# A two-layer graph network on one core: turns by 32x32 squares on the vector engine in place of matmul transposes

## The edit

Three kinds of turn (the first sweep's new features, both turns of the second sweep's rows but for the last row, and the turn of the output rows but for the last) are done by VectorE as 16 instructions, each of which transposes the 32x32 squares of 32 partitions x 128 elements; in the first sweep they read the product from PSUM and write `cat`. The ScalarE copies that fed or drained those turns go. Where `scale_tiles` of row 6 stood ahead of the count of block (5, 7), it stands behind it; `biased` is kept for all rows in `cat` and in `centred`, and filled earlier.

```diff
+            def turn_squares(dst, src, sem):
+                for q in range(4):
+                    for b in range(4):
+                        nc.vector.transpose(dst(q, b), src(b, q)).then_inc(sem, 1)
+            def squares(buf):
+                return lambda b, q: buf[b * SQ:(b + 1) * SQ, :].rearrange("p (m q n) -> p q m n", q=4, n=SQ)[:, q]
...
+            def x1_tiles(row):
+                dve.wait_ge(prod_done, NB + row + 1)
+                def tiles(q, b):
+                    kept = cat[q * SQ:(q + 1) * SQ, row * KT:(row + 1) * KT, F:2 * F]
+                    return kept.rearrange("p (m hf) f -> p hf m f", hf=2)[:, b // 2, :, b % 2 * SQ:(b % 2 + 1) * SQ]
+                halves = [squares(turned), squares(prod)]
+                turn_squares(tiles, lambda b, q: halves[b // 2](b, q), cat_kept)
...
@@ y_and_norm
+                if r == LAST:
+                    x2 = by_half(turned[:, :])
+                    dve.wait_ge(turned_done, NB + 1)
+                else:
+                    x2 = by_half(square[:, :])
+                    dve.wait_ge(act_ready, NB + q + 1)
+                    turn_squares(squares(square), squares(act_t), x2_turned)
+                    dve.wait_ge(x2_turned, SQUARES * q)
...
                 nc.vector.tensor_scalar(node[:, :], centred[:, :], 0.0, None, ALU.max).then_inc(h_ready, 1)
+                if r < LAST:
+                    dve.wait_ge(h_ready, NB + q + 1)
+                    turn_squares(squares(feat_t), squares(node), h2_turned)
...
@@ finish
-                dve.wait_ge(turned_done, 4 * NB + r + 1)
+                dve.wait_ge(column_added, COLUMN[(1, r, 0)] + 1)
...
+                turn_squares(squares(feat_t), squares(partial[:, r, :]), out_turned)
+                dve.wait_ge(out_turned, SQUARES * (r + 1))
...
@@ the vector engine's program
+                    if i == 1:
+                        x1_tiles(row - 1)
                     if i == 2:
                         keep_agg2(row - 1)
...
+            x1_tiles(LAST)
             x2_sum(LAST)
...
             take_counts(LAST - 1)
+            count((1, LAST - 2, LAST))
             scale_tiles(LAST - 1)
-            count((1, LAST - 2, LAST))
             take_column(LAST, LAST)
...
@@ the scalar engine's program
-                nc.scalar.copy(feat_t[0:F, :], turned[0:F, :]).then_inc(feat_kept, 1)
                 nc.scalar.copy(partial[F:P, row, :], turned[F:P, :]).then_inc(self_kept, 1)
-                nc.scalar.copy(feat_t[F:P, :], prod[F:P, :]).then_inc(feat_kept, 1)
                 nc.scalar.copy(partial[0:F, row, :], prod[0:F, :]).then_inc(self_kept, 1)
-                act.wait_ge(turned_done, NB + row + 1)
-                nc.scalar.copy(cat_part(row, F), by_tile(turned)).then_inc(cat_kept, 1)
```

More of the change, by code:

```diff
@@ L22 @@
 TILES = (0, F)
+SQ = 32
+SQUARES = 16
 EARLY = {1: [(2, 0), (3, 0)], 2: [(3, 1), (4, 0), (4, 1)], 3: [(4, 2), (5, 0), (5, 1), (5, 2)]}
@@ L130, in gnn_program @@
         square = pre
-        biased = [node, centred]
         total = sb("total", [P, KT])
@@ L190, in gnn_program @@
         out_step = sem("out_step")
+        out_turned = sem("out_turned")
+        x2_turned = sem("x2_turned")
+        h2_turned = sem("h2_turned")
         bias_added = sem("bias_added")
@@ L206, in cat_part, with biased @@
             return cat[:, col * KT:(col + 1) * KT, lo:lo + F]
+        def biased(r):
+            return cat_part(r, 0) if r > 0 else by_tile(centred)
         def by_half(buf):
@@ L314, in x1_products @@
                 pe.wait_ge(act_ready, row + 1)
-                pe.wait_ge(cat_kept, NB + row)
+                pe.wait_ge(cat_kept, NB + SQUARES * row)
                 pe.wait_ge(self_kept, NB + 2 * row)
+                if row == 0:
+                    pe.wait_ge(feat_kept, NB)
                 nc.tensor.matmul(turned[:, :], w1[0:F, :], act_t[0:F, :], start=True, stop=True, skip_group_check=True)
@@ L319, in x1_products, with x2_turn, h2_turn @@
                                  skip_group_check=True).then_inc(prod_done, 1)
[L321 to L324, removed]
             def own_part(row):
-                pe.wait_ge(cat_kept, NB + row + 1)
+                pe.wait_ge(cat_kept, NB + SQUARES * (row + 1))
                 stream((0, row, row), second(banks[row % 3], row == 0))
                 owned[row] = pairs[0]
[L331 to L334, removed]
+            def x2_turn():
+                pe.wait_ge(act_ready, NB + 1)
+                pe.wait_ge(cat_kept, NB + SQUARES * NB)
+                pe.wait_ge(self_kept, 3 * NB)
                 turn(act_t)
-            def h2_turn(r):
-                pe.wait_ge(h_ready, 2 * NB - r)
+            def h2_turn():
+                pe.wait_ge(h_ready, NB + 1)
+                pe.wait_ge(y_ready, 2)
                 turn(node)
@@ L343, in g2_product @@
                     pe.wait_ge(w3_in, 2 * 16)
-                pe.wait_ge(feat_kept, 4 * NB - r)
+                    pe.wait_ge(feat_kept, NB + 1)
+                else:
+                    pe.wait_ge(h2_turned, SQUARES * (LAST - r))
                 if r < LAST:
@@ L360, in down_column @@
                 column_end[(down, col)] = pairs[0]
[L362 to L366, removed]
             def last_column():
@@ L380, in last_column @@
                     for c in range(PAIRS):
-                        if part == 0 and c == 1:
-                            out_turn(LAST - 1)
                         if part == 1 and c == 2:
-                            pe.wait_ge(out_step, 3 * LAST - 2)
                             turn_part(0)
@@ L430, in _ @@
                     if i == 0:
[L431 to L434, removed]
+                        stream((0, r, col), emit, {2: lambda: x1_products(row - 1)})
                         if row < 3:
@@ L437, in _ @@
                     elif i == 1 and row > 2:
-                        stream((0, r, col), emit, {1: lambda: x1_turn(row - 1)})
+                        stream((0, r, col), emit)
                         own_part(row - 1)
@@ L444, in _ @@
             stream((0, LAST, LAST - 2), second(banks[LAST % 3]), {2: lambda: x1_products(LAST)})
-            stream((0, LAST, LAST - 1), second(banks[LAST % 3]), {1: lambda: x1_turn(LAST)})
+            stream((0, LAST, LAST - 1), second(banks[LAST % 3]))
             own_part(LAST)
@@ L449, in _ @@
             pe.wait_ge(agg2_kept, 2 * LAST)
-            stream((1, LAST - 1, LAST), second(one, True), {2: lambda: x2_turn(LAST)})
+            stream((1, LAST - 1, LAST), second(one, True), {2: x2_turn})
             stream((1, LAST - 2, LAST), second(two, True),
-                   {1: lambda: h2_turn(LAST), 2: lambda: g2_product(LAST)})
+                   {1: h2_turn, 2: lambda: g2_product(LAST)})
             g2_kept(LAST)
@@ L455, in _ @@
             summed[LAST - 1] = pairs[0]
-            stream((1, LAST - 2, LAST), first(two, True), {3: lambda: x2_turn(LAST - 1)})
+            stream((1, LAST - 2, LAST), first(two, True))
             down_column(LAST, LAST, {1: lambda: counts(LAST - 1)})
@@ L459, in _ @@
             stream((1, LAST - 3, LAST), both(one, True),
-                   {0: lambda: h2_turn(LAST - 1), 1: lambda: g2_product(LAST - 1)})
+                   {1: lambda: g2_product(LAST - 1)})
             g2_kept(LAST - 1)
@@ L463, in _ @@
             summed[LAST - 2] = pairs[0]
-            down_column(LAST - 1, LAST - 1, {1: lambda: counts(LAST - 2), 3: lambda: x2_turn(LAST - 2)})
+            down_column(LAST - 1, LAST - 1, {1: lambda: counts(LAST - 2)})
             down_column(LAST, LAST - 1)
             stream((1, LAST - 3, LAST - 1), both(one),
-                   {0: lambda: h2_turn(LAST - 2), 1: lambda: g2_product(LAST - 2)})
+                   {1: lambda: g2_product(LAST - 2)})
             g2_kept(LAST - 2)
@@ L475, in _ @@
                     if i == 0 and r > 1:
-                        stream((1, row, col), both(pair, True), {2: lambda: x2_turn(r), 3: lambda: counts(r)})
+                        stream((1, row, col), both(pair, True), {3: lambda: counts(r)})
                     elif i == 1 and r > 1:
-                        stream((1, row, col), both(pair), {1: lambda: h2_turn(r), 2: lambda: g2_product(r)})
+                        stream((1, row, col), both(pair), {2: lambda: g2_product(r)})
                     elif col > row:
@@ L488, in _ @@
                         if (row, col) == (2, 2):
-                            between = {1: lambda: counts(1), 3: lambda: x2_turn(1)}
+                            between = {1: lambda: counts(1)}
                         if (row, col) == (4, 2):
-                            between = {1: lambda: h2_turn(1), 3: lambda: g2_product(1)}
+                            between = {3: lambda: g2_product(1)}
                         if (row, col) == (5, 1):
-                            between = {2: lambda: x2_turn(0), 3: lambda: counts(0)}
-                        if (row, col) == (6, 1):
```

(62 more changed lines are left out.)

## The computation

```python
deg = jnp.maximum((adj != 0).astype(jnp.float32).sum(-1), 1.0) ** (-0.5)
h = jnp.maximum(_layernorm(x), 0.0)
u = h
for k in range(2):                                   # layer 0
    u = jnp.tanh(jnp.concatenate([adj @ u, u], axis=1) @ W0[k])
x = x + u
h = jnp.maximum(_layernorm(x), 0.0)
out = x + jax.nn.relu((h - deg[:, None] * (adj @ h)) @ W1 + b)
```

## Baseline

| | |
|---|---|
| median of 3 runs | 1421.11 us (1420.63 to 1421.57) |
| profiled execution | 1420.06 us, its span 1418.2 us |
| TensorE matmul busy | 1390.1 us (98%) |
| VectorE busy | 767.2 us (54%) |
| ScalarE busy | 67.4 us (5%) |
| GpSimd busy | 41.3 us (3%) |
| moved by DMA | 542.30 MB, mean 382 GB/s |

### Profiler output for the unedited kernel

The page is one execution under the profiler, slowest core; times in us unless marked ns, Lnnn a source line. Parts: engine busy times, 40 slices in busy tenths (PEclk is TensorE's granted clock), DMA queues, the critical chain, the costliest instruction groups (busy, mean ns, idle before and its releaser), DMA issues.

```text
span 1418.2 us, 15813 instructions
## 1 busy us (share of the span) xinstructions
PE 1390.1 (98%) x6784; PEld 478.2 (34%) x6784; DVE 767.2 (54%) x778; ACT 67.4 (5%) x111; POOL 41.3 (3%) x25
## 2 busy tenths in 40 slices
PE   6989999999999999999999989999999999999998
PEld 2423333333333333333333333333333333333333
DVE  5223533635915385965946766828458424745234
ACT  1110000000000000000001000000000000000000
POOL 2100000000000000000001000000000000000020
PEclk9999999999999999999999989999999999999999
DMA  9999999999988996965976698989989999999998
GB/s 370 420 421 421 421 421 422 421 420 421 421 374 358 411 414 275 421 254 206 421 304 255 273 422 343 414 357 387 396 347 414 394 420 421 421 421 421 421 421 331
DMA packets 77157, 542.30 MB, mean 382 GB/s; under 512 B 9376, under 2 KB 9632, under 8 KB 11552
## 3 DMA queue, kind: packets, MB, share of 16 engines
q1 hardware_dynamic: 76176, 541.10, 92.5%
q10 hardware_dynamic: 912, 0.20, 0.1%
HBM read 539.16 MB, written 2.10 MB: 382 GB/s over the span
## 4 chain that ended last, share of the span: by engine, by line
PE 86%; DVE 7%; DMA 6%; issue 1%; ACT 0%; POOL 0%; DVEq 0%; POOLq 0%
PE acc L225 54%; PE side L225 28%; DVE tally L538 6%; DMA ring<-in_adj 6%; PE turned L273 1%; PE prod L279 1%; PE turned L317 1%; PE side L306 1%; PE acc L393 0%; DMA xres<-in_x 0%; PE prod L289 0%; POOL rstd L824 0%; DVE pre L552 0%; ACT tally_bf L796 0%; DVE partial L560 0%
## 5 line engine op out<-in xcount | busy, mean ns | idle before, releaser
L225 PE MATMUL acc<-ring,cat 128*64 128x512 f32 x4192 | 917.1, 594 | 4.2 <-DMA ring<-in_adj 3.6
L538 DVE SCALAR_TENSOR_TENSOR tally<-ring,tally 128x1024 uint8<-128x1024 f32 x504 | 617.1, 1225 | 76.3 <-DMA ring<-in_adj 45.9
L225 PEld LDWEIGHTS acc<-ring,cat 128*64 128x64 f32 x4192 | 297.3, 137 | 587.0 <-issue 575.7
L225 PE MATMUL side<-ring,cat 128*64 128x512 f32 x1920 | 423.8, 596 | 0.9 <-DMA ring<-in_adj 0.9
L225 PEld LDWEIGHTS side<-ring,cat 128*64 128x64 f32 x1920 | 136.6, 138 | 268.9 <-issue 265.0
L613 DVE TENSOR_TENSOR partial<-partial,side 128x512 f32<-128x512 f32 x34 | 23.3, 686 | 167.3 <-PE side L225 167.3
L824 POOL TENSOR_TENSOR rstd<-var,minus_half 128x8 f32<-128x8 f32 x16 | 29.9, 1867 | 1307.7 <-DVE var L595 1265.8
L572 DVE TENSOR_TENSOR pre<-acc,partial 64x512 f32<-64x512 f32 x16 | 11.0, 689 | 82.1 <-PE acc L225 81.8
L560 DVE TENSOR_TENSOR partial<-acc,partial 64x512 f32<-64x512 f32 x10 | 6.9, 689 | 87.2 <-PE acc L225 87.0
L535 DVE TENSOR_SCALAR tally<-ring 128x1024 uint8<-128x1024 f32 x8 | 5.6, 694 | 66.5 <-DMA ring<-in_adj 66.4
L781 ACT ACTIVATE act_t<-pre 128x512 f32<-128x512 f32 x8 | 5.0, 629 | 571.5 <-DVE pre L552 571.5
(11 more groups left out here) (68 smaller groups left out, 210.9 us busy)
## 6 DMA issues: line engine op xcount, KB each, us to landing
ring<-in_adj SPq DMA_DIRECT2D x512, 1024.0 KB, 16.5
xres<-in_x SPq DMA_DIRECT2D x8, 256.0 KB, 15.7
out<-xres SPq DMA_DIRECT2D x7, 256.0 KB, 17.4
out<-xres SPq DMA_DIRECT2D x2, 128.0 KB, 1.8
w<-in_w ACTq DMA_DIRECT2D x6, 16.0 KB, 8.8
w<-in_w ACTq DMA_DIRECT2D x2, 32.0 KB, 6.9
bias<-in_b ACTq DMA_DIRECT2D x1, 32.0 KB, 11.7
```

The lines of the kernel that those rows point to most:

```text
L225: return nc.tensor.matmul(out, weights, ring[:, n % RING, s, half * HALF:(half + 1) * HALF], start=start, stop=False, skip_group_check=True)
L538: nc.vector.scalar_tensor_tensor(out=tally[:, row], in0=tile_in, scalar=0.0, in1=tally[:, row], op0=ALU.not_equal, op1=ALU.add).then_inc(c ...
```

## Expected

TensorE was taken to bound the kernel from about 196 to 788 us, VectorE to 820, unbroken transfers at 421 GB/s from 1150. Some 17 us gained by 1150, about 1 us given back at the tail: 1405 us, range 1398 to 1416.

## Measured

New time over old: 1.0244, so slower.

The change makes the kernel slower: 1456.37 us median (1453.15 to 1456.92) against 1421.22, ratio 1.0244 (95% interval 1.0231 to 1.0257). The profiled execution took 1456.47 us, its span 1454.6.

What follows compares the result with a forecast made beforehand.

Steps and rivals of the forecast that it cites:

- Moving a block's count ahead of a scaling: Second sweep, row 6: a 10.24 us count fills VectorE's 9.68 us wait; TensorE resumes 10 us earlier, clock gives about 2.
- A square costs 0.22 us, a turn 3.5 us: VectorE's transposes: a 128-element square estimated at 0.22 us from longer instructions and overlap in a row, 3.5 us a turn.
- The turns of rows 5 to 2 leave TensorE and give 4.8 us: Second sweep: 8 turns of rows 5 to 2 taken off TensorE save 4.8 us by 1150 us.
- Six turns of the first sweep count in full, 3.6 us: First sweep: of 8 turns off TensorE, six before 730 us count, 3.6 us; the first two are hidden by transfers.
- The tail loses about 1 us: End of the kernel: about 1 us is given back, as squares of the last but one row delay the last additions.
- The strongest way to slower: Square 0.5 us, turn 8 us: tallies end no earlier, columns and products wait for tiles; near 1430 us; slower: 0.06.

## Afterwards

### Why the forecast of 1405 us was wrong

The prediction gave 1405 us, range 1398 to 1416; it came out at 1456.37, on the other side. The main cause: squares in the second sweep put two turns of 5.31 us on VectorE between a row's sum and everything that TensorE waits for behind it. They cost 34.9 us (1443.29 us with second-sweep and first-sweep squares, 1408.39 with first-sweep squares alone, the output turned by matmuls in both). Of the loss, 26.0 us hung on one 0.16 us copy: moved ahead of three counts in three rows, it brought the changed kernel to 1430.41 us. The squares of the output rows cost another 13.1 us.

How little room there was shows in row 4 of the second sweep, for one. VectorE before the change, from the row's sum to the read of its degree counts:

```profile
865.33 1.41 DVE L572 TENSOR_TENSOR pre<-acc,partial 64x512 f32<-64x512 f32 x2 [7.48 <-PE acc L225]
...
884.66 0.16 DVE L544 COPY degree<-prod 128x8 f32<-128x8 f32 x1
```

TensorE's product before the change, which overwrites the PSUM bank of those counts:

```profile
887.47 1.04 PE L279 MATMUL prod<-w,feat_t 128*64 128x128 f32 x16
```

The same row's sum in the kernel after:

```profile
858.35 1.41 DVE L589 TENSOR_TENSOR pre<-acc,partial 64x512 f32<-64x512 f32 x2 [3.92 <-PE acc L232]
```

Point by point:

- *Moving a block's count ahead of a scaling fills a wait, ends a 7.46 us stall and gives back about 2 us by the clock; TensorE resumes 10 us earlier.* The mechanism was right where nothing else is changed: alone it ended the stall and took 11.0 us off (1410.15 us). In the changed kernel TensorE still stood 6.06 us there and resumed only 4.7 us earlier (815.89 against 820.60). The row's sum came 2.2 us earlier and not 4.2 (765.50 against 767.65), and its two turns by squares took 3.6 us more than reckoned, so they filled much of the time that the move had freed.
- *A square costs 0.22 us, a turn 3.5 us.* This term failed: a square took 0.302 us, the next began 0.03 us after its end, and 16 took 5.31 us. The estimate counted on overlap, such as two 128x256 additions in a row show, which took 0.75 us together and 0.42 each. The squares do not overlap. The Trainium skill, "VectorE: DVE Perf Modes", section "Two Vector instructions with no wait between them", says, as a model, that a Vector instruction starts only when the earlier ones have finished if its input or output begins in another quadrant of 32 partitions than the last one in the same memory. Here the source quadrant changes from square to square, and the trace agrees: start to start is 0.33 us for 0.302 us of duration. No run here turned squares in another order, so this reason for it is not tested.
- *The turns of rows 5 to 2 leave TensorE and give 4.8 us.* This is the step that lost most. It counted what leaves TensorE and did not follow the longer chain to the next thing that TensorE needs. Before the change the product of row 4 came 22.1 us after the row's sum (887.47 less 865.33), and the read of the counts at 19.3 us (884.66). After the change TensorE was ready for the product at 20.8 us (879.2 less 858.35), but the read came only at 26.4 us (884.77). A slack of 2.8 us became a wait of 5.85. This happened in three rows, 17.5 us in all, each time with a slow stretch behind it: in row 4 a clock of 0.73 over 11 us, and 9.10 us for 32 matmuls that take 7.04. By estimate a turn of 3.5 us would still have left about 2 us of wait (5.85 less twice 1.8), so the mis-sized square was not the whole error.
- *Six turns of the first sweep count in full, 3.6 us.* The runs show 1.8 us at best. The prediction put no wait for the squares into this sum. TensorE waited 1.65 us for them at 205.75 us, and reached the next row's product 2.3 us later than before the change (306.01 against 303.72). Each of the five rows behind it gave back about 0.7 us, so it reached the sweep's last product 1.4 us earlier (724.32 against 725.72).
- *The tail loses about 1 us.* It lost 13.1 against the same turns done by matmuls. One output row occupied VectorE for 8.13 us against 6.87 us of TensorE a column, so a backlog was never worked off and TensorE stood 11.8 us at the end. (VectorE could begin the first output row only at 1389.07 us, when the inverse roots of the degrees were there and TensorE had finished two columns.) At 3.5 us a turn the round would by estimate have been 6.3 us, less than a column. Seven rounds at 1.8 us less each make 12.7 us, near the 13.1, so the mis-sized square explains the tail by this estimate; no run had such a square.
- *The strongest way to slower: a square of 0.5 us, products waiting for tiles, 1430 us.* The side was right, the mechanism only in part: 0.33 us was enough, and in three rows TensorE waited not for squares, which had been done for over 3 us, but for a bank read queued behind other work.

For the 26.0 us, VectorE's busy time as such was not the matter: with the copy moved it worked the same 908.9 us. With that copy moved and the output's turns back on TensorE the kernel took 1419.58 us, 36.8 us less; the two steps one by one add up to 39.1, a difference within the intervals of these times. With all of the second sweep's squares taken out it took 1408.39 us, another 11.2 less.

### What to carry to other kernels

When work moves from a full engine to a half-idle one that sits in the same dependency chain, first write down the slack of each wait behind the chain and compare the added length with it (here 2.8 us in a row; for an output row, the 6.87 us of a column into which its round must fit); the time taken off the full engine counts only where the slack holds. Look for cheap instructions that release a shared buffer and put them ahead of long ones in an engine's order: a 0.16 us copy behind 7.66 us of counting cost 26 us in three rows. And test the parts of a change alone: one moved line was worth 11 us here, and the rest of the change buried it.

### What the runs showed of the hardware that was not expected

- A transpose of 32x32 squares of 32 partitions x 128 fp32 took 0.302 us from SBUF and 0.308 to 0.316 from PSUM (medians). Sixteen of them from SBUF, each reading other partitions than the one before, took 5.31 us, with no overlap. Four matmul transposes of the same 128x512 tile held TensorE for 0.59 us.
- TensorE lost more than its standing time: after 6 us without a matmul the 16 small products took 1.98 us instead of 1.04, and the clock averaged 0.73 of 2.4 GHz over the next 11 us.
